# Rounded attention: the image side computed inside the units of the first feed-forward

## The diff under test

An object `Images` takes over the image side up to the rounded image_embeds and their averages. Its steps are called from the units of the first feed-forward: after VectorE's and ScalarE's work of unit v, and on TensorE between the products of unit v+1 and the down product of unit v. Two banks that the units leave free (r6, r7) hold its products, and its results are kept for the attention. Both ternary halves (five small weights, then f1 and f2) and the scale of the context move too; the shifts of the context go from ScalarE to VectorE. The attention keeps the norm, both keys (both now on ScalarE, interleaved with the turning of x) and the text product; the largest magnitude of x is now taken per quad. `Ternary.vector` is cut into four methods and `scale_vector` into two, with the same instructions.

```diff
@@ -1226,6 +1227,11 @@
         @block.sync
         def _(sp):
             load_next(sp)
+            im.loaded = k.loads["even"]
+
+        @block.gpsimd
+        def _(pool):
+            im.rn.gpsimd(pool, ("ctx", "vis", "img"))
 
         @block.tensor
         def _(pe):
...
@@ -1248,6 +1254,7 @@
             for v, (e, c) in enumerate(units):
                 if v + 1 < len(units):
                     up(v + 1)
+                im.tensor(pe, v)
                 n = CHUNKS0[c][1]
                 pe.wait_ge(hidden_ready, v + 1)
                 if c == 0:
...
                     act.copy(tokens(e), down_banks[:, e % 2, :].rearrange("p (b c) -> p b c", c=SEQ // E0)
                              ).then_inc(down_ready, 1)
+                im.scalar(act, v)
+            im.scalar(act, len(units))
 
         @block.vector
         def _(dve):
             tr.vector(dve)
+            link = linked(dve, im.step)
...
                                   ALU.mult).then_inc(hidden_ready, 1)
+                im.vector(dve, link, v)
             for n in range(QUADS):
                 dve.wait_ge(back_done, n + 1)
                 xq = k.x[:, 4 * n:4 * n + 4, :].rearrange("p a d -> p (a d)")
...
+            im.vector(dve, link, len(units))
 
 
...
+    def begin(self, tag, names):
+        nc = self.k.nc
+        self.peaks_ready = Signals.new(nc, f"{tag}_round_peaks")
+        self.top_ready = Signals.new(nc, f"{tag}_round_top")
+        self.scaled = Signals.new(nc, f"{tag}_scaled")
+        self.shifted = {name: Signals.new(nc, f"{tag}_shifted_{name}") for name in names}
         self.done = 0
...
-def attention1(k, load_next):
+SMALL = LINEARS[0:5]
+
...
+class Images:
+
+
...
+
+        self.k, self.w = k, attention1_weights(k)
+        self.w_scale = sb("w_scale", [P, 8])
+        self.f1T = sb("f1T", [P, 2, F1X], BF16)
+        self.f2T = sb("f2T", [P, 4, D], BF16)
+        self.wT = {name: sb(f"{name}T", [C if name == "d2v" else D, D], BF16) for name in SMALL}
+        self.rounded = sb("rounded", [P, TOK], BF16)
+        self.average = sb("average", [P, BATCH])
+        self.rn = Rounding(k, sb)
+        self.loaded = None
...
+        self.step = sem("step")
+        self.w_turned, self.w_ready = sem("w_turned"), sem("w_ready")
+        self.done = {name: sem(f"{name}_done") for name in ("vis", "img")}
+        self.ready = {name: sem(f"{name}_ready") for name in ("vis", "img")}
+        self.round_ready = {name: sem(f"{name}_rounded") for name in ("ctx", "vis", "img")}
+
+    def quads(self, v, first):
+
+        return range(2 * (v - first), 2 * (v - first) + 2) if 0 <= v - first < QUADS // 2 else ()
+
+    def cols(self, n):
+        return slice(n * QUAD, (n + 1) * QUAD)
+
+    def bank(self, n):
+        return (self.k.r6, self.k.r7)[n % 2]
+
+    def tensor(self, pe, v):
+
+        k, w, tn = self.k, self.w, self.tn
+        if v == 0:
+            tn.tensor(pe)
+        if v == 3:
+            pe.wait_ge(tn.made, 1)
+            for i, name in enumerate(("d2v", "img", "txt")):
+                n = C if name == "d2v" else D
+                pe.transpose(k.r6[0:n, i * D:(i + 1) * D], w[name], k.ident[:, :])
+            for i, name in enumerate(("att0", "att1")):
+                for part in range(2):
+                    at = i * D + part * 64
+                    last = pe.transpose(k.r7[:, at:at + 64], w[name], k.ident[0:64, 0:64])
+            last.then_inc(self.w_turned, 1)
+        for n in self.quads(v, 5):
+            pe.wait_ge(self.w_ready, len(SMALL))
+            pe.wait_ge(self.round_ready["ctx"], n + 1)
+            after(pe, self.ready["vis"], n - 1)
+            pe.matmul(self.bank(n)[:, :], self.wT["d2v"][:, :], self.rounded[0:C, self.cols(n)], start=True,
+                      stop=True).then_inc(self.done["vis"], 1)
+        for n in self.quads(v, 14):
+            pe.wait_ge(self.ready["vis"], QUADS)
+            pe.wait_ge(self.round_ready["vis"], n + 1)
+            after(pe, self.ready["img"], n - 1)
+            pe.matmul(self.bank(n)[:, :], self.wT["img"][:, :], self.rounded[:, self.cols(n)], start=True,
+                      stop=True).then_inc(self.done["img"], 1)
+        if v == 18:
+            pe.wait_ge(tn.made, 2)
+            pe.wait_ge(self.ready["img"], QUADS)
+            for c in range(4):
+                for half_in in range(2):
+                    last = pe.transpose(self.bank(half_in)[:, c * P:(c + 1) * P],
+                                        w["f1"][:, c * 2 * D + half_in * D:c * 2 * D + (half_in + 1) * D],
+                                        k.ident[:, :])
+            last.then_inc(self.w_turned, 1)
+        if v == 19:
+            pe.wait_ge(self.w_ready, len(SMALL) + 2)
+            for c in range(4):
+                last = pe.transpose(k.r6[:, c * D:(c + 1) * D], w["f2"][:, c * P:(c + 1) * P], k.ident[:, :])
+            last.then_inc(self.w_turned, 1)
+        if v == 23:
+            pe.wait_ge(self.w_ready, len(SMALL) + 3)
+
+    def scalar(self, act, v):
+
+        k, rn = self.k, self.rn
+        if v == 3:
+            act.wait_ge(self.w_turned, 1)
+            for i, name in enumerate(SMALL):
+                bank, at, rows = (k.r6, i * D, C if i == 0 else D) if i < 3 else (k.r7, (i - 3) * D, D)
+                act.copy(self.wT[name][:, :], bank[0:rows, at:at + D]).then_inc(self.w_ready, 1)
+
+        def widen(name, linear, n):
+            i = LINEARS.index(linear)
+            act.wait_ge(self.done[name], n + 1)
+            act.activation((self.vis if name == "vis" else self.img)[:, self.cols(n)], self.bank(n)[:, :],
+                           ACT.Identity, bias=self.w[f"b_{linear}"], scale=rn.out_scale[:, i:i + 1]).then_inc(
+                               self.ready[name], 1)
+
+        def shift(name, nth, value, n):
+            act.wait_ge(rn.scaled, nth)
+            if n >= 2:
+                act.wait_ge(self.round_ready[name], n - 1)
+            elif name == "img":
+                act.wait_ge(self.round_ready["vis"], QUADS - 1 + n)
+            rn.shift_scalar(act, name, rn.tmp[n % 2][:, :], value[:, self.cols(n)])
+
+        for n in self.quads(v, 5):
+            widen("vis", "d2v", n)
+        for n in self.quads(v, 12):
+            shift("vis", 2, self.vis, n)
+        for n in self.quads(v, 14):
+            widen("img", "img", n)
+        if v == 18:
+            act.wait_ge(self.w_turned, 2)
+            for half_in in range(2):
+                act.copy(self.f1T[:, half_in, :], self.bank(half_in)[:, :]).then_inc(self.w_ready, 1)
+        if v == 19:
+            act.wait_ge(self.w_turned, 3)
+            act.copy(self.f2T[:, :, :].rearrange("p c n -> p (c n)"), k.r6[:, :]).then_inc(self.w_ready, 1)
+        for n in self.quads(v, 21):
+            shift("img", 3, self.img, n)
+
+    def vector(self, dve, link, v):
+
+        k, rn, tn = self.k, self.rn, self.tn
+        if v == -1:
+            link(dve.memset(rn.round[:, :], ROUND))
+            link(dve.memset(rn.parts[:, :, :], 0.0))
+            link(rn.peak_vector(dve, "ctx", 0, k.ctx_peaks[:, :]))
+            rn.top_vector(dve, "ctx", 1)
+            dve.wait_ge(k.load_even, self.loaded)
+            tn.sums_vector(dve, link)
+        if v == 0:
+            rn.factors_vector(dve, link, "ctx", (), self.w_scale)
+        if v == 1:
+            tn.scales_vector(dve, link, self.w_scale)
+            rn.out_scale_vector(dve, link, rn.INPUTS.index("ctx"), ("d2v",), self.w_scale)
+        if v == 2:
+            tn.low_vector(dve, link, 0, len(SMALL))
+            tn.made_vector(dve, 0, len(SMALL))
+        for n in self.quads(v, 3):
+            rn.shift_vector(dve, "ctx", k.spare[0:C, self.cols(n)], k.ctxT[0:C, self.cols(n)])
+            rn.round_vector(dve, "ctx", n, self.rounded[0:C, self.cols(n)], k.spare[0:C, self.cols(n)]).then_inc(
+                self.round_ready["ctx"], 1)
+        for name, value, first in (("vis", self.vis, 7), ("img", self.img, 16)):
+            for n in self.quads(v, first):
+                dve.wait_ge(self.ready[name], n + 1)
+                link(rn.peak_vector(dve, name, n, value[:, self.cols(n)]))
+            if v == first + QUADS // 2 - 1:
+                rn.top_vector(dve, name, QUADS)
+        if v == 11:
+            rn.factors_vector(dve, link, "vis", ("img",), self.w_scale)
+            tn.low_vector(dve, link, len(SMALL), len(LINEARS))
+        if v == 12:
+            tn.made_vector(dve, len(SMALL), len(LINEARS))
+        for n in self.quads(v, 13):
+            rn.round_vector(dve, "vis", n, self.rounded[:, self.cols(n)], rn.tmp[n % 2][:, :]).then_inc(
+                self.round_ready["vis"], 1)
+        if v == 20:
+            rn.factors_vector(dve, link, "img", ("att0", "att1"), self.w_scale)
+        for n in {17: (0,), 18: (1,), 19: (2,), 20: (3, 4), 21: (5, 6), 22: (7,)}.get(v, ()):
+            last = dve.tensor_reduce(self.average[:, 8 * n:8 * n + 8],
```

(167 more changed lines are left out.)

100 lines of the change are left out of this document (25 added, 75 removed).

## The program it belongs to

```python
def bitnet_linear(x, W, b):
    w_scale = jnp.maximum(jnp.mean(jnp.abs(W)), 1e-05)
    qW = jnp.sign(W) * (jnp.abs(W) > 0.5 * w_scale).astype(W.dtype)
    i_scale = jnp.maximum(jnp.max(jnp.abs(x)), 1e-8) / 127.0
    qx = jnp.clip(jnp.round(x / i_scale), -128.0, 127.0)
    return jnp.einsum('...i,oi->...o', qx, qW) * (w_scale * i_scale) + b

# feed-forward of layer 0: eight experts, each owns 8 of the 64 tokens of a sequence
h = silu(einsum('becd,edf->becf', x, w1)) * einsum('becd,edf->becf', x, w3)
out = einsum('becf,efd->becd', h, w2)

# attention of layer 1 (text_embeddings = layernorm(x))
vis = bitnet_linear(context, W_d2v, b_d2v)
image_embeds = bitnet_linear(vis, W_img, b_img)
fused = bitnet_linear(text_embeddings, W_txt, b_txt)
for Wa, ba in ((W_att0, b_att0), (W_att1, b_att1)):
    kv = bitnet_linear(image_embeds, Wa, ba)
    k = concatenate([kv, kv], axis=-1)
    attn = softmax(einsum('bse,bpe->bsp', fused, k) * inv_sqrt_e)
    fused = fused + 0.1 * einsum('bsp,bpe->bse', attn, k)
avg_img = mean(image_embeds, axis=1, keepdims=True)
h = relu(bitnet_linear(concatenate([fused, broadcast(avg_img)]), W_f1, b_f1))
return bitnet_linear(h, W_f2, b_f2)
```

## Baseline

| what | us |
|---|---|
| median of three runs (lowest, highest) | 1891.09 (1882.96, 1892.04) |
| the profiled execution: its own time, its span | 1888.31, 1886.6 |
| units of the feed-forward: first product (L1242) to the last copy's start (L1283) | 406.63 to 472.11 |
| turning back and adding to x, end of VectorE's last statistics | 485.49 |
| attention of layer 1: VectorE's first instruction | 486.67 |
| its norm of x begins (L134), its first normalised tile (L169) | 494.97, 497.35 |
| its 19 weight turns on TensorE (L1855 to L1867): busy | 4.60 |
| its first score (L1906) | 567.66 |

### Its profile

The page is one execution under the profiler, slowest core; times in us unless marked ns, Lnnn a source line. Parts: engine busy times, 40 slices in busy tenths (PEclk is TensorE's granted clock), DMA queues, the critical chain, the costliest instruction groups (busy, mean ns, idle before and its releaser), DMA issues. The chain is left out here.

```text
span 1886.6 us, 47705 instructions
## 1 busy us (share of the span) xinstructions
PE 1564.7 (83%) x19267; PEld 1200.2 (64%) x19270; DVE 1234.7 (65%) x2737; ACT 787.0 (42%) x1287; POOL 386.4 (20%) x393
## 2 busy tenths in 40 slices
PE   5799999979348459689939898799968999999487
PEld 4577777743217249557625576588846778777486
DVE  3566666642786782659976787677746667767465
ACT  3344454432274544225520455322234455544353
POOL 1122222200003220312214221000022223233233
PEclk9899999989558859789969999899989999999699
DMA  9940000000000000010000100000030000000111
GB/s 223 274 96 2 3 2 3 2 23 0 13 1 2 1 7 0 1 38 3 2 3 1 42 2 2 1 1 0 0 102 2 2 2 14 2 14 11 31 51 38
DMA packets 78588, 47.95 MB, mean 25 GB/s; under 512 B 15809, under 2 KB 75300, under 8 KB 78388
## 3 DMA queue, kind: packets, MB, share of 16 engines
q1 hardware_dynamic: 76116, 40.82, 9.3%
q0 software_dynamic: 2272, 4.27, 0.7%
HBM read 22.97 MB, written 22.56 MB: 24 GB/s over the span
## 5 line engine op out<-in xcount | busy, mean ns | idle before, releaser
L795 PE MATMUL bank<-ctxT,even 96*128 96x256 f32 x512 | 124.7, 390 | 24.3 <-PEq L49 24.3
L1355 PE MATMUL bank<-l2f_xnT,odd 128*128 (+1 forms) x512 | 132.8, 383 | 0.6 <-DVEq L2810 0.6
L812 PE MATMUL bank<-even,ctxT 96*64 96x512 f32 x512 | 124.0, 605 | 0.4 <-ACT l3x_q L940 0.3
L1089 POOL TENSOR_TENSOR l0x_prob<-l0x_prob,l0x_share 128x1024 f32<-128x1024 f32 x32 | 60.8, 1900 | 303.8 <-DVE l0x_share L1021 303.8
L795 PEld LDWEIGHTS bank<-ctxT,even 96*128 96x128 f32 x512 | 94.9, 196 | 37.3 <-issue 24.7
L1089 POOL TENSOR_TENSOR l3x_prob<-l3x_prob,l3x_share 128x1024 f32<-128x1024 f32 x32 | 60.8, 1900 | 248.6 <-DVE l3x_share L1021 248.6
L1382 ACT ACTIVATE l2f_silu<-bank 128x256 f32<-128x256 f32 x128 | 49.0, 383 | 128.7 <-PE bank L1355 128.7
L1355 PEld LDWEIGHTS bank<-l2f_xnT,odd 128*128 128x128 f32 x512 | 88.4, 193 | 7.6 <-DVEq L2810 0.8
L1370 PEld LDWEIGHTS bank<-odd,l2f_hidden 128*128 128x128 f32 x512 | 75.9, 193 | 19.4 <-DVE l2f_hidden L1401 12.0
L1370 PE MATMUL bank<-odd,l2f_hidden 128*128 128x128 f32 x512 | 80.4, 280 | 7.8 <-DVE l2f_hidden L1401 7.7
L1017 DVE TENSOR_REDUCE l0x_total<-l0x_prob 128x16 f32<-128x1024 f32 x32 | 39.0, 1220 | 71.6 <-ACT l0x_prob L949 71.6
(11 more groups left out here) (443 smaller groups left out, 4012.8 us busy)
## 6 DMA issues: line engine op xcount, KB each, us to landing
expert_rows<-blank SPq DMA_DIRECT2D x8, 2178.0 KB, 21.8
odd<-in_L_ffn_w SPq DMA_DIRECT2D x2, 1408.0 KB, 8.9
l3x_keys<-expert_rows SPq DMA_DIRECT2D x39, 66.0 KB, 1.9
odd<-in_L_ffn_W SPq DMA_DIRECT2D x10, 256.0 KB, 6.0
x<-in_x SPq DMA_DIRECT2D x4, 512.0 KB, 8.2
odd<-in_L_ffn_W SPq DMA_DIRECT2D x1, 2048.0 KB, 8.8
spare<-in_ctx SPq DMA_DIRECT2D x1, 1536.0 KB, 12.2
even<-in_L_xattn_Wq SPq DMA_DIRECT2D x2, 512.0 KB
```

The lines of the kernel that those rows point to most:

```text
L795: last = pe.matmul(ring[bank][:, e * GT:(e + 1) * GT], wk[:, p * P:(p + 1) * P], k.ctxT[0:C, g * GT:(g + 1) * GT], start=True, stop=True)
L812: last = pe.matmul(ring[b][r * SEQ:(r + 1) * SEQ, :], k.ctxT[0:C, at:at + SEQ], w[:, :, r, :], start=True, stop=True)
L1089: pool.tensor_tensor(a.prob[u % 3][:, :, :], a.prob[u % 3][:, :, :], spread(a.share[u % 2][:, :], SEQ), ALU.mult).then_inc(a.prob_ready, 1)
L1355: last = pe.matmul(out, self.up[:, e, c * P:(c + 1) * P], moving, start=True, stop=True)
```

## Expected

It took TensorE to bound the feed-forward units and a serial chain the attention; 1891 us less 53 saved plus 19 cost (6.5 TensorE work, 10 stalls, about 2.5 last roundings) gave 1857 us, between 1843 and 1874.

## Measured

The edit saved 1.8% of the run time.

Four runs of the changed kernel gave a median of 1855.74 us (1854.55 to 1857.29), against 1891.09 us before: a ratio of 0.9821, 95% interval 0.9801 to 0.9842. The profiled execution took 1854.55 us, its span 1852.7 us.

The account below looks back on a forecast made before the run.

Parts of the forecast that it names:

- What bounds the stages: Feed-forward units: TensorE bound, 9.82 of 10 us busy; attention: no engine, a serial chain of 81.0 us to its first score.
- What VectorE gets in the units: Feed-forward units: VectorE gets 16 peaks and as many roundings, which by sums fit into the slack, but not evenly.
- Saved: Attention's start to first score: of 81.0 us only the x side stays, some 28 us, saving 53 us.
- both keys fit on ScalarE beside the x side: Attention before its first score: ScalarE has room for both keys beside the x side's some 28 us.
- TensorE's added work: Feed-forward units: sixteen products and the weight turns add an estimated 6.5 us at the full clock, all on the path.
- Stalls: Around units 13 to 17: 10 us, as TensorE, in order, waits ahead of its down product.
- The kind of stall: Units 13 to 17: widening, shifting and down copy meet on ScalarE; shifts wait for VectorE's rounding of two quads earlier.
- The tail: Behind the units, after the turn back: the last four roundings cost about 2.5 us.
- The way to slower: Units: stalls thin TensorE's work, its clock halves, 65 us grow by as much again, about 1920 us; slower: chance 0.04.

## Review

### Why the prediction came out right

The main cause of the faster kernel is overlap: the attention's image side, a chain of peaks, scales, roundings and products that is mostly VectorE's and ScalarE's work, stood alone on the path; now it runs beside the feed-forward's products, in which VectorE was busy only 16.35 of 66.06 us and ScalarE 18.70. Two measurements show it. With every step of the change kept, but the image side run after the feed-forward's units instead of between them, the kernel took 1880.33 us, and the chain stood on the path with 45.05 us; interleaved, the same steps lengthen the feed-forward's block by 18.0 us and the kernel takes 1855.74. Most of the rest of the gain is a wait of VectorE at the attention's head, 7.04 us, for GpSimd's first maximum across partitions: taken away alone in the kernel before, it was worth 7.05 us. 45.05 and 7.16 (its effect on the way to the first score) make 52.2 of the 52.8 us by which that way got shorter. That leaves 0.6 for the attention's other new order, if the chain cost the old attention as much as it costs by itself, which no run shows.

Point by point:

- What bounds the stages, by the prediction TensorE in the units and no engine in the attention, but a serial chain. The first held: 64.19 of 66.06 us busy. The second was put too strongly: VectorE was busy 63.57 of the 80.99 us up to the first score, and 39.24 of 45.80 where the image side ran by itself. So it was as much VectorE's load as the turns of a chain that moved into the units' slack.
- What VectorE gets in the units, by the prediction 16 peaks and as many roundings, some 18 us by their durations before: it got 35.7 us (52.06 for 16.35), since the context's shifts and roundings, the averages and the ternary weights came too. It still fitted into the slack, as the prediction had it.
- Saved, by the prediction: 81.0 us from the attention's start to its first score become some 28, so 53. Measured: 80.99 to 28.20 us, 52.8. Within it the norm took 3.5 us instead of 2.4, mostly since ScalarE does a key's widening and then a table load of 1.28 us ahead of the square root (VectorE waits 1.17 us for it instead of 0.39), the peaks 4.9 instead of 5.5, and the shifts and roundings 7.0 instead of 7.4. That both keys fit on ScalarE beside the x side was nearly true: VectorE waits 1.05 us for the last key product.
- TensorE's added work, by the prediction 6.5 us: it is busy 72.34 us in the units instead of 64.19, so 8.2 more, of which 1.8 belong to a clock that sagged; 6.4 are left. With the shifts moved to VectorE the clock of the units read 1.00 and TensorE was busy 70.32 us, 6.1 more than before.
- Stalls, by the prediction 10 us around units 13 to 17: this term was mis-sized and for the greater part misplaced. TensorE's waits grew by 6.6 us (7.8 instead of 1.2). Only 2.2 of the 7.8 us lie in those units, all in unit 15; the two longest waits, 2.29 us ahead of unit 23's down product and 1.57 ahead of unit 9's, lie outside. What came besides was the 1.8 us of lower clock after the gap in unit 15, which the prediction had only as a way to a much slower kernel. The two make 8.4.
- The kind of stall was right: ScalarE, in order, does shifts, widenings and the down copy ahead of the next silu, and a shift waits for VectorE's rounding of two quads earlier (2.08 us ahead of unit 23's silu). With the sixteen shifts put on VectorE the units took 4.05 us less and the clock stayed full around unit 15.
- The tail, by the prediction 2.5 us: 3.2.
- The way to slower, a clock at half throughout the units, showed itself in two short spots only: windows of 4 to 8 us in the units read 0.98 to 1.00, but for one of 0.61 that lasts 4 us behind unit 15's gap, and the last 2.2 us, behind unit 23's gap, read 0.77.

Sum by the prediction: -53 + 19. Measured: -52.8 + 18.0, and -0.3 in the stage behind, together -35.1 us; the spans differ by 33.9, since the units began 0.7 us later and half a microsecond came later still. The 0.7 us lie ahead of the change's steps: VectorE began the feed-forward's block at 394.61 us after and at 393.30 before (392.94 to 394.40 in the other three kernels, which are the same up to there), and the turning of x then took 0.65 us less. That the cost came out at 18.0 us beside a predicted 19 is in part luck: the stall term was 3.4 us too large, and the lower clock, which had no term in the sum, and the longer tail took up 2.5 of that.

The Trainium skill says on its page "Perfetto Trace Analysis", section "Optimizing Scalar/DVE Operations", that some operations can be performed by either ScalarE or VectorE, and that moving some work to ScalarE may make sense where VectorE is saturated. The traces agree that the shifts run on either, at 0.8 us a pass on ScalarE and 0.48 on VectorE. Here the move went the other way and took 4 us off the units, though by load ScalarE was not saturated: it was busy 40.43 of 80.90 us. By the timeline, what counted was the order of its work ahead of the silu; no run tried the shifts on ScalarE in another order.

### What to carry to other kernels

A chain of reductions over whole tensors that depends on the inputs alone can be moved from the path into an earlier stage that is bound by another engine; its price there is what the bound engine gets plus the turns in which it waits, here 18 us for a chain of 45 (6.4 of added work, 6.6 of waits, 1.8 of lower clock, 3.2 behind the units). Step it so that every producer is a unit or two ahead of its consumer, as here. The waits that are left suggest putting the steps behind what the bound engine waits for next, which no run here tried; a sum of busy times does not tell of an in-order engine that does filler work first. Look at the head of a stage for a request to GpSimd: sending it early and taking the answer late was worth 7.05 us by itself here.

### What the runs showed of the hardware

GpSimd's first maximum across partitions in the old attention began 6.49 us after its memset had ended, though VectorE had delivered the input at 487.43. GpSimd, then VectorE, in the kernel before:

```profile
486.59 0.98 POOL L2118 MEMSET l1x_padded<- 128x512 f32 x2 [102.61 <-POOLq L49]
494.07 0.38 POOL L1766 PARTITION_ALL_REDUCE l1x_top<-l1x_peak  x1 [6.49 <-issue]
```

```profile
494.48 0.15 DVE L1749 TENSOR_SCALAR l1x_scale<-l1x_top 128x1 f32<-128x1 f32 x1 [7.04 <-POOL l1x_top L1766]
```

The Trainium skill, page "GPSIMD Engine Reference", section "Instruction dispatch", says that the first call to a freshly loaded routine also pays a load of about 6 us that no instruction in the profile shows. The 6.49 us without an instruction, and the 5.6 and 5.7 us of two later cases below, agree in size. With the request sent and the answer taken only after the normalising, GpSimd began no earlier (494.29), but VectorE no longer waited for it.

The traces show where this delay begins: at a pair of MODIFY_POOL_CONFIG records in GpSimd's own queue, which stand where GpSimd goes over from other work to the reduction, though not behind a memset alone that follows a reduction. The first line is of the kernel before, at the head of the attention, the second of the kernel after, at the head of the feed-forward (durations in ns, then first and last start in us):

```profile
L1766 POOLq MODIFY_POOL_CONFIG  x2: 11/11/11, 487.5 to 487.6; - x2
```

```profile
L1807 POOLq MODIFY_POOL_CONFIG  x2: 11/11/11, 394.6 to 394.6; - x2
```

The reductions of the kernel after:

```profile
406.68 0.38 POOL L1807 PARTITION_ALL_REDUCE l1x_top<-l1x_peak  x1 [21.39 <-DVE l1x_peak L1782]
...
505.32 0.99 POOL L2239 MEMSET l1x_padded<- 128x512 f32 x2 [29.00 <-POOLq L49]
523.11 0.35 POOL L1807 PARTITION_ALL_REDUCE l1x_top<-l1x_peak  x1 [16.79 <-DVE l1x_peak L1782]
...
593.82 0.38 POOL L1807 PARTITION_ALL_REDUCE l1x_top<-l1x_peak  x1 [10.62 <-issue]
```

The one at 406.68 has its records 12 us ahead of the request and starts 0.14 us after the VectorE instruction that it waits for (406.39 + 0.15). The one at 523.11 has no records of its own, for only a memset came between it and the last reduction, and starts 0.18 us after its input (522.77 + 0.16). The one at 593.82 has records at 588.1, after other work of GpSimd; its input was there at 588.30, and it starts 5.5 us later (5.7 after the records), although GpSimd had stood idle for 10.62 us. The kernel before has the same delay there, with records at 622.4 to 622.5 and the reduction at 628.06. So, in these runs, idle time of GpSimd does not hide the delay by itself; what hides it is the time between these records and the request. The changed kernel still pays it once: VectorE waits 5.93 us for the reduction at 593.82, and no run took that wait away.

TensorE's clock fell behind short gaps. Around unit 15 it was busy 2.37 of 4 us at the full clock, and the next 4 us were granted 0.61 on average, between the levels of 1.2 and 2.4 GHz; in the 8 us behind them it was at 0.98 again. Around unit 9's wait of 1.57 us it stayed at 1.00 (busy 3.37 us from 435 to 439, then 3.06 from 439 to 443). The image products and turns that added 6.4 us of TensorE's work among the units, nearly all of it at the full clock, were the greater part of 15.59 us in a stage of their own at 0.54, which was measured with the image side run after the units.
